# Attention with a gated feed-forward on one core: order of four score tiles in each unit's last round, and order of VectorE's work at the end

### Which function is being tuned?

```python
def attention(xn, Wq, Wk, Wv, Wo):           # xn = layernorm(x)
    Q, K, V = xn @ Wq.T, xn @ Wk.T, xn @ Wv.T
    scores = einsum('bhqd,bhkd->bhqk', rope(Q), rope(K)) * 16 ** -0.5
    scores = where(causal, finfo.min, scores)
    pattern = softmax(scores, axis=-1)
    return einsum('bhqk,bhkd->bqhd', pattern, V).reshape(b, t, d) @ Wo.T

def ffn(xn):
    h = fwht(xn * SU_ug) / 64
    up, gate = h @ W_up.T * (Wscale_up * 64), h @ W_gate.T * (Wscale_gate * 64)
    h = fwht(silu(gate) * up * SU_dp) / 64
    return h @ W_down.T * (Wscale_dp * 64)

out = x + attention(xn) * silu(ffn(xn))
```

### Which lines change?

The tile list of the last round is reordered: of 19, 17, 18, 16 (masked, unmasked, masked, unmasked) it becomes 17, 19, 18, 16 (unmasked, masked, masked, unmasked). At the end VectorE gates the first half of the features of chunk LAST - 1 in round END + 3, ahead of the head scaling of the last chunk; `divide(1)` comes ahead of the second gating; `gate_last(1, 0)` comes ahead of `end_low(2)`. GpSimd waits for the low part of the last chunk before its first addition, and does the second addition after the low part of the first half.

```diff
-TILES = [TILES[k] for k in (0, 4, 2, 3, 1, 5, 6, 12, 11, 9, 10, 7, 8, 14, 13, 15, 19, 17, 18, 16)]
+TILES = [TILES[k] for k in (0, 4, 2, 3, 1, 5, 6, 12, 11, 9, 10, 7, 8, 14, 13, 15, 17, 19, 18, 16)]
@@ GpSimd @@
-            for o in range(DC):
-                add_x(LAST - 1, o)
+
+            pool.wait_ge(low, LAST + 1)
+            add_x(LAST - 1, 0)
             pool.wait_ge(fin_high, 2)
             pool.wait_ge(divided, 2)
             pool.tensor_tensor(fin_lo[:, LAST % QC, FIN[1][1]], o_raw[LAST % QC][:, FIN[1][1]],
                                fin_hi[:, LAST % QC, FIN[1][1]].bitcast(F32), op=ALU.subtract).then_inc(early_low, 1)
+            add_x(LAST - 1, 1)
             for o in range(DC):
                 add_last_x(pool, 1, o)
@@ VectorE @@
                 if z == END + 3:
                     end_high(0)
                     end_low(0)
+                    gate_piece(LAST - 1, 0)
                     scale_heads(LAST)
                     high_part(LAST)
                     low_part(LAST)
+            divide(1)
+            gate_piece(LAST - 1, 1)
+            divide(2)
+            gate_last(1, 0)
+            end_low(2)
+            gate_last(1, 1)
             for o in range(DC):
-                gate_piece(LAST - 1, o)
-            divide(1)
-            divide(2)
-            end_low(2)
-            for m in (1, 2):
-                for o in range(DC):
-                    gate_last(m, o)
+                gate_last(2, o)
             for o in range(DC):
                 add_last_x(dve, 2, o)
```

### Where does the old version spend its time?

One profiled execution on the slowest core, in us unless ns is written; L12 is line 12 of the kernel. 1 busy time (PEld: TensorE's weight loads), 2 busy tenths in 40 slices (PEclk: granted clock), 3 DMA queues, 4 the chain that ended last, 5 costly groups with the idle time before them and its releaser, 6 DMA issues. The chain is left out here.

```text
span 806.6 us, 14555 instructions
## 1 busy us (share of the span) xinstructions
PE 789.4 (98%) x5232; PEld 480.7 (60%) x5232; DVE 568.6 (70%) x1021; ACT 498.3 (62%) x686; POOL 411.0 (51%) x472
## 2 busy tenths in 40 slices
PE   9999999999999999999999999999999999999987
PEld 4678788888765555555555555555555555555534
DVE  5876645455687777777878777787777777777637
ACT  4576355463534777657677665677766667666472
POOL 3878678574743363321755434267453236736233
PEclk9999999999999999999999999999999999999999
DMA  9262444344541122343333453334344343445222
GB/s 318 85 200 93 157 156 157 105 134 151 173 114 48 54 80 68 89 109 94 108 110 111 113 171 93 94 107 131 110 118 134 105 94 97 133 126 169 81 83 73
DMA packets 61247, 95.71 MB, mean 119 GB/s; under 512 B 10552, under 2 KB 27640, under 8 KB 61176
## 3 DMA queue, kind: packets, MB, share of 16 engines
q1 hardware_dynamic: 59176, 92.42, 37.7%
q10 hardware_dynamic: 2000, 2.36, 0.9%
HBM read 57.54 MB, written 36.95 MB: 117 GB/s over the span
## 5 line engine op out<-in xcount | busy, mean ns | idle before, releaser
L1564 ACT ACTIVATE probs<-ps 128x1024 f32<-128x1024 f32 (+1 forms) x320 | 292.6, 938 | 98.1 <-PE ps L1391 95.9
L1686 DVE TENSOR_REDUCE mx<-ps 128x4 f32<-128x512 f32 (+1 forms) x192 | 215.7, 1134 | 61.0 <-PE ps L1368 39.2
L1249 POOL TENSOR_SCALAR_AFFINE_SELECT probs<-probs 128x256 f32<-128x256 f32 (+1 forms) x192 | 92.5, 485 | 256.2 <-ACT probs L1564 255.8
L1681 DVE CUSTOM_DVE_ANT_0 ps<-ps,tri 128x512 f32<-128x512 f32 (+1 forms) x256 | 154.4, 650 | 47.3 <-PE ps L1368 47.3
L1413 PE MATMUL ps<-probs,v_ones 128*32 128x512 f32 (+3 forms) x1584 | 157.0, 486 | 0.1
L1391 PE MATMUL ps<-q_s,k_s 64*128 64x512 f32 (+3 forms) x768 | 145.1, 402 | 5.4 <-DVE mx L1686 1.5
L1368 PE MATMUL ps<-k_s,q_s 48*128 48x512 f32 (+3 forms) x768 | 135.9, 383 | 3.2 <-DVE mx L1681 1.2
L1391 PEld LDWEIGHTS ps<-q_s,k_s 64*128 64x128 f32 x768 | 67.3, 184 | 109.0 <-issue 61.8
L1368 PEld LDWEIGHTS ps<-k_s,q_s 48*128 48x128 f32 x768 | 69.3, 184 | 63.0 <-ACT probs L1564 34.6
L343 PE MATMUL ps<-xh,wug_hi 128*128 128x512 f32 x256 | 105.6, 413 | 1.0 <-DVE rot L898 1.0
L398 POOL TENSOR_TENSOR a_sb<-a_sb,u_sb 128x512 f32<-128x512 f32 x64 | 82.4, 1296 | 44.1 <-ACT u_sb L371 23.1
(11 more groups left out here) (151 smaller groups left out, 1055.8 us busy)
## 6 DMA issues: line engine op xcount, KB each, us to landing
scr_qk<-kinds SPq DMA_DIRECT2D x64, 256.0 KB, 2.4
q_s<-scr_qk SPq DMA_DIRECT2D x64, 128.0 KB, 2.8
k_s<-scr_qk SPq DMA_DIRECT2D x64, 128.0 KB, 3.0
scr_heads<-o_raw SPq DMA_DIRECT2D x30, 256.0 KB, 2.1
scr_v<-v_st SPq DMA_DIRECT2D x16, 256.0 KB, 2.9
q_s<-scr_qk SPq DMA_DIRECT2D x64, 64.0 KB, 2.9
k_s<-scr_qk SPq DMA_DIRECT2D x64, 64.0 KB, 3.0
v_raw<-scr_v SPq DMA_DIRECT2D x16, 256.0 KB, 2.9
```

The costliest lines, as they stand in the source:

```text
L1249: pool.affine_select(out=part, in_=part, compare_op=ALU.is_ge, fill=0.0, base=0, pattern=pattern, channel_multiplier=-1).then_inc(cut, 1)
L1564: act.activation(probs[:, n % 2, p, :, 0:w], ps[:, bank:bank + 2, 0:w], ACT.Exp, scale=SCALE).then_inc(exp_ok, 1)
L1681: last = dve.tensor_tensor_reduce(part_of, part_of, sh.tri[:, CH - w:CH], 1.0, LOWEST, ALU.add, ALU.max, mx[:, v % 2, kind, h, i % TPC:i % ...
L1686: last = dve.tensor_reduce(out[:, :, pairs[0]:pairs[0] + n], ps[:, banks[0]:banks[0] + 2, 0:n * w].rearrange('p e (x k) -> p e x k', x=n), ...
```

### How long did it take before?

| | us |
|---|---|
| time, median of 3 runs (lowest to highest) | 808.71 (808.56 to 809.42) |
| profiled execution: its time; its span in the trace | 808.33; 806.6 |
| busy: TensorE matmul, VectorE, ScalarE, GpSimd | 789.4, 568.6, 498.3, 411.0 |
| max reduction of 128 x 1024, mean of one | 1.22 |
| fused mask and max of 128 x 512, mean of one (two per tile) | 0.72 |
| idle time of TensorE ahead of the projection of the first half at the end | 0.93 |

### What was predicted before the run?

TensorE was taken to bound the body and a chain through VectorE the end. From 808.7 us, 1.3 for the tile order and 0.6 for the end were subtracted, giving 806.8 us, range 805.2 to 808.6.

### What happened to the run time?

Run time stayed within half a per cent, down by 0.42%.

The changed kernel took 805.17 us (median of 5 runs, 804.54 to 805.96), against 809.42 us for the kernel before in the runs beside it. The ratio is 0.9958, with a 95% interval of 0.9947 to 0.9969: 3.4 us less (2.5 to 4.3) by the 808.7 us of before. The two medians differ by 4.2 us; the ratio and its interval are what the argument uses. The forecast of 806.8 us had the direction and a range that holds the outcome at its low edge, but only 1.9 us of gain. The profiled execution took 805.96 us, the slowest of the five, and its span is 804.2 us, 2.4 us less than before.

The account below looks back on a forecast made before the run.

Parts of the forecast that it names:

- 0.11 us is lost in each unit: Unit's last round: TensorE waits for VectorE's masked read before the second tile, losing some 0.11 us per unit.
- fifteen rounds give 1.6 us, of which 1.3 remain: Tile order in the last rounds: fifteen give about 1.6 us, counted as 1.3 us for possible small stalls elsewhere.
- discount for small stalls: Body of the kernel: small stalls elsewhere may take back some of the 1.6 us, so 1.3 was counted.
- feared stall of 0.2 us in each unit: Last round: masked middle pair frees third tile's banks late, stalling fourth tile and scores 0.2 us; slower had chance 0.06.
- the way to 810.5 us: Strongest way to a slower kernel: late banks from the masked middle pair, time 810.5 us; slower had chance 0.06.
- the first gating falls into an idle stretch: End: first gating falls into the wait for the spread sums, so the first reciprocal starts 1.3 us earlier.
- the second half sets the end: End: second reciprocal starts about 0.5 to 0.6 us earlier and its half sets the end, so 0.6 us remains.
- the other 0.7 us isn't on the path: End: the other 0.7 us of the first reciprocal's 1.3 us earlier start doesn't shorten the kernel.

### Why the prediction had the direction and too small a size

**Main cause.** TensorE waited in each unit's last round for VectorE to read the first tile, because the second tile goes to the same PSUM banks. With the tile order changed alone the kernel took 2.9 us less (1.9 to 4.0), with the end changed alone 1.3 us less (0.6 to 2.0), with both 3.4 us less (2.5 to 4.3). With the first tile left masked and only the second and third swapped, nothing was won (ratio 0.9997, 0.9989 to 1.0006). In the traces the tile order gives 2.4 us and the end 1.1 us, 3.5 in sum. So some two thirds of the gain are that one read: two fused mask-and-max instructions, 1.41 us, gave way to one reduction of 1.23 us, and TensorE arrives between the two ends.

**That 0.11 us is lost in each unit: the mechanism was right, the term too small.** The prediction took the spacing from four 256-column matmuls to the second tile, 0.40 us, less the 0.29 us that the same four had elsewhere. The start of the second tile came 0.12 us sooner, which is the term. But the four matmuls of the second and third tile also shrank from 0.73 to 0.68 us, and together a round wins 0.17 us. The 0.73 stood in the rows of before, and only the starts had been compared. The one round of before in which TensorE didn't wait, at 348 us, had 0.28 us of spacing and 0.68 us for the four, as all have after the change. The lesson is in the reading: here a stalled group cost the delay of its start and also a longer group. On the second part the Trainium skill, "TensorE: Matmul & The Clock Gate", under "Step-by-step: what each phase is for", says that the 128-cycle drain of a matmul overlaps the fill of the next one, and that an isolated matmul can't hide it; an estimate from that page is 128 cycles at 2.4 GHz, 0.05 us. The trace agrees in size, 0.73 against 0.68 us at a granted clock of 1.00; no run here shows that it is the drain.

**That fifteen rounds give 1.6 us, of which 1.3 remain: wrong.** It was 14 rounds, since one had no wait to lose, times 0.17 us: 2.4 us. The discount for small stalls that would take some back had no row behind it, and none of that kind was seen: with the matmuls of both traces lined up by number, TensorE's lead over the kernel before moved between these rounds by about 0.1 us at most, up or down, apart from late loads (below). The masked neighbours held up no later wait, so the feared stall of 0.2 us in each unit, the way to 810.5 us, was zero. (Fifteen such stalls are 3.0 us; the 810.5 doesn't follow from the other terms.) In the round shown VectorE ended the third read (its last record, before and then after) 3.48 us behind the start of the four 256-column matmuls in both:

```profile
557.13 0.14 DVE L1681 DVE_READ_ACCUMULATOR2_ANT mx<- 128x1 f32 x1
```

```profile
555.90 0.14 DVE L1683 DVE_READ_ACCUMULATOR2_ANT mx<- 128x1 f32 x1
```

TensorE came to the fourth tile, which needs those banks, 0.82 us behind the read's end before the change (558.09) and 0.64 us behind it after (556.68), behind twelve matmuls of feed-forward work; in the tightest unit, at 318 us, the margin fell from 0.34 to 0.15 us.

**Why TensorE must wait at all.** The Trainium skill, "PSUM — Partial Sum Buffer", under "PSUM bank collisions raise a hardware error", says that a matmul must not write to a bank while another engine reads it and that the kernel has to guard this with semaphores; the same page, under "Engine vs sequencer instructions", says that matmuls start and complete in program order. The trace shows the guard and the order: the masked read ended at 554.14 us, the second tile started at 554.19, and no later matmul went ahead of it. No run here leaves the guard out.

**That the first gating falls into an idle stretch: right, and worth what was said.** The prediction named 0.6 us for the end, with the second reciprocal 0.5 to 0.6 us earlier. With that gating alone moved, the second reciprocal began 4.00 instead of 4.65 us behind the low part of the last chunk, and the span ended 0.6 us sooner. The timed runs alone don't show it (ratio 0.9997, 0.9989 to 1.0006, which has room for 0.6 us). The gating just fits: it ended at 790.29 us and the scaling of the heads began at 790.21 by the records.

**That the second half sets the end and the other 0.7 us isn't on the path: right for the reciprocal, wrong for what comes behind.** In the trace of before two paths to the second half's projection were nearly tied:

```profile
799.85 0.36 PE L1470 MATMUL ps<-q_s,end_hi 128*128 128x256 f32 x1 [0.93 <-POOL q_s L1328]
...
801.65 0.39 PE L1470 MATMUL ps<-q_s,end_hi 128*128 128x256 f32 x1
```

```profile
801.07 0.43 DVE L1775 TENSOR_TENSOR q_s<-o_raw,q_s 128x256 fp32r<-128x256 f32 x1 [0.47 <-ACT q_s L1616]
```

VectorE had the second half ready at 801.50 us; TensorE, at work from 799.85 on for the first half and for matmuls ahead of the second, came to it at 801.65. The gating that was moved stood ahead of both paths, so its time was won. After the whole change the two are as close (VectorE's half was ready at 799.47 us, TensorE was through with the rest at 799.49), so both would have to shrink for more. With the first reciprocal ahead of both gatings and no gating moved, only one path got shorter: the second reciprocal stayed at 4.65 us, and TensorE's 0.93 us of idle time ahead of the first half's projection turned into 0.74 us ahead of the second's. Still the span ended 0.4 us sooner, which the sum lacked. It adds up: 0.6 + 0.4 = 1.0 us, and the whole change of the end gave 1.1 us (11.8 against 12.9 us from the low part). The 0.4 us lies behind the second half's projection. These are the last steps of the chain that ended last, before and then after:

```profile
803.10 0.57 DVE spread L1076
803.66 0.34 DVEq L988
```

```profile
801.04 0.42 DVE spread L1076
801.46 0.33 DVEq L988
```

The last but one addition took 0.57 us beside GpSimd's own and 0.42 us once GpSimd had finished, 0.15 us less. Another 0.2 us lies at the last store, whose issue on SyncE is here before and then after:

```profile
804.26 0.46 SPq L1170 DMA_DIRECT2D out_t<-spread  x1
```

```profile
801.87 0.43 SPq L1170 DMA_DIRECT2D out_t<-spread  x1
```

VectorE's last addition ended at 804.00 us before, and SyncE was still issuing the store ahead of it (803.78 for 0.43 us); after, the addition ended at 801.80 and the store went out at 801.87, because the first half's stores had been issued earlier. From the last issue to the end of the span it was 2.3 us in both. On the addition the Trainium skill, "SBUF — State Buffer", under "SBUF: two separate sides", says that a VectorE instruction with two SBUF inputs and a GpSimd one that reads SBUF take turns on a shared port pair, the later one blocked until the other has ended. The trace agrees in part: GpSimd's addition ran from 802.65 to 803.38 us, 0.28 us of it beside VectorE's, and VectorE's was 0.15 us longer.

**The span and the time differ in what they show.** The span fell by only 2.4 us, though 2.4 us of tiles and 1.1 us of the end are in it. Some 0.8 us went to a late load of row maxima (the wait for these loads was 1.2 us in total instead of 0.4) and 0.3 us to a wait for the low part of chunk LAST - 1, which a late load held up. A kernel with an unchanged body, in which only the gating was moved, showed the late load of row maxima too (0.9 us in total), so the change isn't needed for it. The timed runs, five of them, gave 3.4 us.

### What carries over to other kernels?

Where consecutive tiles share PSUM banks with little work between them, put the tile with the quickest reader first, and the slow readers where TensorE has other work before it comes back to their banks. Such a wait of a tenth of a microsecond hardly shows in a list of waits (the 14 here are in none); compare the spacing of the same instructions where they are and aren't held up, and the length of the group behind them as well, and multiply by how often the round comes. At an end that runs through one engine, work moved into an idle stretch ahead of all parts was won in full here, while swapping two steps ahead of the last part only changed which part waited; what the swap did win, 0.4 us, came from additions and stores that no longer crowded at the very end.

### What did the runs show of the hardware?

A broken stream of matmuls cost TensorE 0.05 us beyond the wait itself: four 512-column matmuls took 0.73 us behind a stall and 0.68 us without one, at a granted clock of 1.00. An addition of 128 x 256 on VectorE took 0.57 us with one of GpSimd beside it for 0.28 us, and 0.42 us alone. The wait for the loads of row maxima from 660 to 786 us was 0.4, 0.9 or 1.2 us in total from one execution to another, also between kernels with the same body, so a single span can hide or feign 0.8 us.
